# A vision transformer tower: maximum of the feed-forward values part by part, and another order of steps

### What does this kernel compute?

```python
def act_quant(x):
    scale = 127.0 / jnp.clip(jnp.max(jnp.abs(x), axis=-1, keepdims=True), 1e-05)
    return jnp.clip(jnp.round(x * scale), -128, 127) / scale

def bit_linear(x, w):
    xq = x + jax.lax.stop_gradient(act_quant(x) - x)
    wq = w + jax.lax.stop_gradient(weight_quant(w) - w)
    return jnp.einsum('bsd,hd->bsh', xq, wq)

h = bit_linear(x, w1)                                  # 256 -> 1024
h = depthwise_conv1d(h.transpose(0, 2, 1), conv_w, conv_b)   # 3 taps over the rows of an image
h = h.transpose(0, 2, 1)
h = jax.nn.silu(h)
return bit_linear(h, w2)                               # 1024 -> 256
```

### Which lines change?

`b_amax` on VectorE loses its reduction over all of `v`. Instead ScalarE writes the absolute value of each part, once its Silu is done, into a ring of four places that shares memory with `vq`, and VectorE takes a running maximum into `vmax`, seven steps per group, inside the loop over the parts. The list of steps gets another order.

```diff
-ORDER = ("b_spread:2 b_round:2 c_cols4:3 c_rt:3 a_pv:1 c_rank:3 a_pv2:1 b_f2:2 b_f2b:2 s_l1:1 a_out:1 "
-         "a_tok:0 a_tok2:0 s_bias:0 b_ln2:1 c_st3:2 b_norm2:1 c_ln3:2 s_fuse:0 b_q:1 "
-         "a_ln:0 c_slot:3 c_slot2:3 c_cols3:2 b_f1a:1 a_norm:0 c_yv:2 a_cols:0 s_tern:0 b_f1b:1 c_v:2 b_f1c:1 a_proj:0 "
-         "b_f1d:1 c_sc:2 a_proj2:0 a_prod:0 b_amax:1 c_pv:2 a_soft:0 c_ln4:2 ").split()
+ORDER = ("b_spread:2 b_round:2 c_cols4:3 a_pv:1 c_rt:3 a_pv2:1 b_f2:2 s_l1:1 c_rank:3 b_f2b:2 a_out:1 b_ln2:1 "
+         "a_tok:0 a_tok2:0 c_st3:2 b_norm2:1 c_ln3:2 b_q:1 c_slot:3 a_ln:0 c_slot2:3 c_cols3:2 b_f1a:1 "
+         "s_bias:0 b_f1b:1 a_norm:0 s_fuse:0 c_yv:2 a_cols:0 b_f1c:1 s_tern:0 c_v:2 b_f1d:1 a_proj:0 c_sc:2 "
+         "a_proj2:0 a_prod:0 b_amax:1 c_pv:2 a_soft:0 c_ln4:2 ").split()
...
+        vabs = vq[:].rearrange("p m t -> p (m t)").bitcast(F32).rearrange("p (j t) -> p j t", t=T)
...
-            f1_mm=8, deq=8, cact=8, cv1=8, cv2=8, silu=8, vmaxs=1, vT_ps=1, qs2=5, diag2=1, scb_ps=1,
+            f1_mm=8, deq=8, cact=8, cv1=8, cv2=8, silu=8, vab=8, vmaxs=7, vT_ps=1, qs2=5, diag2=1, scb_ps=1,
...
 # ScalarE, convolved(g, lo, hi)
-                    if m >= 3:
+                    if 3 <= m < HC + 3:
                         need(act, "cv2", g, m - 2)
                         if m == 3:
                             need(act, "vqs", g - 1)
                         inc(A(v[:, m - 3, :], yc[:, (m - 3) % RING, :], ACT.Silu), "silu")
+                    if m >= 4:
+                        j = m - 4
+                        need(act, "silu", g, j + 1)
+                        if j == 0:
+                            need(act, "f2_mm", g - 1)
+                        if j >= 4:
+                            need(act, "vmaxs", g, max(j - 4, 1))
+                        inc(A(vabs[:, j % 4, :], v[:, j, :], ACT.Abs), "vab")
...
-                convolved(g, HC, HC + 3)
+                convolved(g, HC, HC + 4)
...
 # VectorE, convolved(g, lo, hi)
-                    if m >= 3:
+                    if 3 <= m < HC + 3:
...
+                    if m >= 6:
+                        j = m - 5
+                        need(dve, "vab", g, j + 1)
+                        if j == 1:
+                            need(dve, "vT_ps", g - 1)
+                        else:
+                            need(dve, "vmaxs", g, j - 1)
+                        inc(d.tensor_tensor(vmax[:], vabs[:, 0] if j == 1 else vmax[:], vabs[:, j % 4], ALU.max), "vmaxs")
...
-                convolved(g, HC, HC + 3)
+                convolved(g, HC, HC + 5)
 
             def b_amax(g):
-                need(dve, "silu", g)
-                inc(d.tensor_reduce(vmax[:], v[:].rearrange("p m t -> p t m"), AX, ALU.max, apply_absolute_value=True), "vmaxs")
                 need(dve, "vT_ps", g)
```

### Where does the old version spend its time?

How to read it: one execution, slowest core, us unless ns; L and a number is a source line. 1 busy time by engine, 2 the same in 40 slices (tenths; PEclk the granted TensorE clock), 3 DMA queues, 4 the chain that set the end, 5 groups by cost and what they waited for, 6 DMA issues and landing times.

```text
span 441.6 us, 6583 instructions
## 1 busy us (share of the span) xinstructions
PE 332.8 (75%) x1788; PEld 270.0 (61%) x1789; DVE 282.7 (64%) x892; ACT 124.0 (28%) x254; POOL 122.1 (28%) x146
## 2 busy tenths in 40 slices
PE   0989696846989569898583836574648999999993
PEld 0676574545768358677462525452417999999992
DVE  3069456887789788797886687603713556666662
ACT  1013004810168010492101750011003333333320
POOL 7020014010320201382105502261330243444444
PEclk9988587775999558996557875686586999999998
DMA  8899982000099000013910201020112344444433
GB/s 276 305 313 335 336 257 85 1 0 1 1 370 447 28 1 1 0 42 106 323 49 4 53 0 30 0 56 21 25 41 73 50 73 62 71 73 74 69 48 36
DMA packets 32468, 45.67 MB, mean 103 GB/s; under 512 B 5965, under 2 KB 29690, under 8 KB 31802
## 3 DMA queue, kind: packets, MB, share of 16 engines
q1 hardware_dynamic: 23238, 37.11, 25.4%
q0 software_dynamic: 7968, 5.92, 9.3%
q10 hardware_dynamic: 1236, 2.33, 1.6%
HBM read 22.17 MB, written 23.14 MB: 103 GB/s over the span
## 4 chain that ended last, share of the span: by engine, by line
PE 34%; DVE 29%; DMA 15%; issue 12%; POOLq 4%; POOL 3%; ACT 2%; ACTq 1%; SPq 0%; DVEq 0%
DMA out_rows<-front,yrow 10%; PE psA L562 5%; DVE vmax L1181 4%; DMA inb<-in_inb 3%; PE psA L598 3%; PE psB L700 3%; POOLq L494 3%; PE psA L638 3%; PE psB L713 2%; DVE lnst L1021 2%; PE psB L721 2%; PE psB L745 2%; DVE v L1191 2%; POOL dispatched L480 2%; PE psB L667 1%
## 5 line engine op out<-in xcount | busy, mean ns | idle before, releaser
L500 POOL DMA_INDIRECT out_rows<-front,yrow x26 | 40.3, 1550 | 72.4 <-DVE front L1378 35.9
L789 PEld LDWEIGHTS psB<-xT,v 128*128 128x128 f32 x416 | 52.3, 198 | 3.0 <-ACT xT L967 1.7
L789 PE MATMUL psB<-xT,v 128*128 128x128 f32 x416 | 52.9, 282 | 0.9 <-ACT xT L967 0.9
L798 PE MATMUL psA<-mw,hpad 128*128 x208 | 49.5, 381 | 0.8 <-DVE hpad L1367 0.8
L432 POOL TENSOR_SCALAR lnv<-lnmv 111x3 f32<-111x3 f32 x16 | 3.8, 235 | 149.3 <-DVE lnmv L1024 149.3
L562 PE MATMUL psA<-tokw,front 128*111 128x256 f32 (+1 forms) x144 | 33.2, 391 | 11.7 <-DMA mw<-in_posr 11.7
L798 PEld LDWEIGHTS psA<-mw,hpad 128*128 128x128 f32 x208 | 37.5, 190 | 5.5 <-issue 1.4
L480 POOL DMA_INDIRECT dispatched<-xs,slotu x24 | 33.8, 1407 | 15.5 <-DVE slotu L1296 8.8
L562 PEld LDWEIGHTS psA<-tokw,front 128*111 128x111 f32 (+1 forms) x144 | 24.8, 173 | 18.9 <-issue 11.4
L1367 DVE TENSOR_SCALAR hpad<-psB,mb 128x128 f32<-128x128 f32 x104 | 29.3, 344 | 6.1 <-PE psB L789 5.2
L963 ACT ACTIVATE v<-mw 128x1024 f32 x26 | 27.5, 1057 | 18.6 <-issue 18.6
(11 more groups left out here) (239 smaller groups left out, 652.8 us busy)
## 6 DMA issues: line engine op xcount, KB each, us to landing
dispatched<-padrow SPq DMA_DIRECT2D x5, 2470.0 KB, 21.4
mw<-in_mw SPq DMA_DIRECT2D x2, 4096.0 KB, 18.3
front<-in_pat SPq DMA_DIRECT2D x4, 888.0 KB, 5.2
front<-dispatched SPq DMA_DIRECT2D x26, 130.0 KB, 2.3
out_rows<-padrow SPq DMA_DIRECT2D x1, 3328.0 KB
mw<-in_w1f SPq DMA_DIRECT2D x1, 1024.0 KB, 9.4
mw<-in_w2f SPq DMA_DIRECT2D x1, 1024.0 KB, 10.6
front<-in_mb SPq DMA_DIRECT2D x1, 1024.0 KB, 6.1
```

Of the source, the lines that this page charges most:

```text
L500: p.indirect_dma_start(out=out, out_offset=bass.IndirectOffsetOnAxis(ap=yrow[:, q:q + 1], axis=0), in_=yb[:, j, :], in_offset=None, comput ...
L789: ins = mm(psB[:, j, f * 128:(f + 1) * 128], w1s[:, j, c, f * 128:(f + 1) * 128], xbT[:, j, c, :], start=(c == 0), stop=(c == DC - 1))
L798: ins = mm(psA[:, 2 + j, 0:D], hTe[:, j, f, :], mw2[:, bass.ds(e, 1), f, :], start=(f == 0), stop=(f == FFC - 1))
```

### How long did it take before?

| | |
|---|---|
| median of 3 runs | 441.84 us (441.63 to 445.07) |
| the profiled execution, its own time | 443.42 us |
| its span in the profile | 441.6 us |
| TensorE matmul busy | 332.8 us (75%) |
| VectorE busy | 282.7 us (64%) |
| ScalarE busy | 124.0 us (28%) |
| GpSimd busy | 122.1 us (28%) |

### What happened to the run time?

The kernel now needs 1.0% less time.

The changed kernel takes 439.1 us (median of 4 runs, 436.87 to 441.19) against 442.0 us, where 436.0 us was forecast. The measured ratio is 0.9898, 95% interval 0.9859 to 0.9936, so it is 1.0% faster; the ratio is not the quotient of these two medians, which by itself would be 0.9934.

What follows compares the result with a forecast made beforehand. VectorE, nearly continuously busy, was taken as the bound in the stages touched. From 441.8 us, 3.5 (last group), 2.0 (order) and 0.5 (start) were subtracted, giving 435.8, forecast as 436.0 us, range 428 to 443.

Steps and rivals of the forecast that it cites:

- VectorE saves 8 us, a maximum costs 0.39 us: VectorE, per group: seven maxima at 0.39 us, 2.7 in all, replace the 4.70 us reduction, saving about 2.0 us, 8 in all.
- ScalarE has room for the absolute values, without reloads of its tables: ScalarE, per group: 32 absolute values of about 442 ns add 3.5 us, which fits if no function table is reloaded.
- The last group gains 3.5 us, because the reduction stands bare there: Last group, behind the convolution: only one Silu, absolute value and maximum trail the last part, so 3.5 us are gained.
- The other three groups gain nothing, because the score products hide the reduction: Other three groups: TensorE's 5.14 us of score products mostly hide the reduction, transposes wait only 0.92 us; no gain counted.
- The new order brings 1 us in each of two periods: Where attention's weighing and the routing steps both exist: weighing comes ahead of routing, gaining 1.0 us in each of two periods.
- The start gains 0.5 us, because the sums of the weights come earlier: Start of the kernel: the sums of the weights, for which TensorE waits 2.05 us, come about 0.5 us earlier.
- The strongest rival: Three periods: hidden parts before value matmuls and held query/key copies delay score products 2.5 us each, 443.5 us; no separate chance.

### Why was the prediction right in direction and too large in size?

The main cause of the measured 1.0% (medians 442.0 and 439.1 us, ratio 0.9898): the change gained nearly 9 us and gave 5.7 back in the second period (a period is the time from one group's token sums to the next group's). In the profiled executions the gains are 2.1 us at the start and 1.3 and 2.2 us behind the maxima of the third and fourth period, all three of which the new order alone brings too (2.4, 1.1 and 2.0), and 3.2 us in the last group, from the maximum with the order's help. The loss: in the second period TensorE waits 2.06 us for ScalarE to copy the queries behind its last absolute value, its granted clock falls from 1.00 to 0.50, and the attention's score products, 36 matmuls which stand ahead of the transposes of the maximum, take 7.68 us instead of 4.08. With matmuls whose result nobody reads put into that wait, the period shrank from 58.15 us to 54.95 (seven of them) and 55.26 (three). So about 3 us of the loss are the clock's; the rest is delay.

- *VectorE saves 8 us, a maximum costs 0.39 us.* Right where other work follows: VectorE starts the next instruction 0.37 to 0.39 us after a maximum. A maximum that follows the one before it at once starts only 0.92 us after it, since it waits for its result. VectorE's busy time fell by 6.8 us.
- *ScalarE has room for the absolute values, without reloads of its tables.* Right as to the tables: about 0.43 us each, nine table loads as before. But the last of them stand ahead of the copies of the queries, and in the second period TensorE waits for these.
- *The last group gains 3.5 us, because the reduction stands bare there.* Right: 3.23. With the old reduction cut to one part of eight, that stretch got 4.9 us shorter. The maximum with the old order brought only 1.3 us there, so the new order has a share in it.
- *The other three groups gain nothing, because the score products hide the reduction: the transposes wait only 0.92 us for it.* The step that failed is the term of zero for the group of the second period: it took the score products' time as given. It is not; it goes by the clock. That group lost 5.0 us up to the maxima and 0.7 behind them: its score products started 3.5 us later and took 3.6 us longer. The 0.92 us was read from one period; in the second and third the wait was 1.97 and 1.77 us, and cutting the reduction to one part brought 3.2, 1.3 and 1.7 us in the three groups, so it was mostly hidden in two of them only. That these two came out at nearly zero (0.2 us longer each) is a balance that the forecast did not name (see the rival below).
- *The new order brings 1 us in each of two periods.* Right in direction, too small: 1.3 and 2.2 us. Which of the moved steps brings it was not separated.
- *The start gains 0.5 us, because the sums of the weights come earlier.* That step came, with 0.46 us. The start gained 2.1 us all the same, because the first group's projections took 6.73 us instead of 8.40 and its score products 4.29 instead of 5.54, at a granted clock of 1.00 where the kernel before had 0.50 in part. This is no firm gain: in five profiles with the new order the start took 66.9 to 68.1 us four times and 71.2 us once, in five with the old order 69.9 to 70.2.
- *The strongest rival: the score products start 2.5 us later in three periods, 443.5 us.* The delay came: after the token sums they start at 20.7 us instead of 18.0 in the third and fourth period, 21.3 instead of 17.8 in the second. In the third and fourth it cost nearly nothing, since the wait for the reduction (1.77 and 0.92 us) is gone and TensorE does the score products in 4.08 us (4.29 and 5.14 before) and the transposes in 0.56 (0.98 before). There was no wait ahead of the score products in either kernel; in the kernel before the clock fell while they ran, in the changed one behind the transposes. Why it fell later was not tested, so this part of the balance counts as luck.

That the total was missed by only 3 us is luck in part, too: the start and the order brought 3.1 us more than their terms, against the 5.7 us of the second period.

What the prediction missed altogether is that neither half works alone. The maximum with the old order takes 454.75 us, 12 us more than before: TensorE finishes its projections while VectorE is still at the maxima, waits 2.89 to 3.56 us, and does the score products partly or wholly at half clock, in 6.3 to 7.6 us. With that wait filled by five idle matmuls it takes 447.5 us, and the score products 4.2 to 4.9. The order with the old reduction takes 441.8 us, no change, because it delays the second attention's scores and VectorE waits 3.3 us for them in the third and fourth period. Together, as the traces read, each fills the other's gap: the maxima go where VectorE would wait, and TensorE's later projections close the gap ahead of the score products. Moving the query and key copies ahead of the last absolute values opens that gap again in all three periods, and gives 447.9 us.

Left open: the filled kernel with the old order took 445 us in two of its runs and 450 in the other two. The trace is of a run of 445.05 us, 1.6 us more than the profiled execution before (443.42). In it the third and fourth period lose 2.0 and 2.4 us up to the maxima, because the score products start 3.4 and 3.7 us later, behind the maxima, while the transposes no longer wait for the reduction. No trace shows what the runs of 450 us lose.

### What carries over to other kernels?

When work is taken off one engine, ask what the other engines do in the time that comes free or is filled: here gaps of 1.9 to 3.6 us on TensorE made the 36 matmuls of the score products 1.5 to 1.9 times as long, which cost about as much as the gap itself once more. Read a duration of a matmul group together with the granted clock of its stretch before using it as a constant in a sum. And when a change of work comes with a change of order, price them together: alone they gave +2.6% and 0%, together -1.0%.

### What was unexpected of the hardware?

The granted clock fell after waits of 1.9 to 3.6 us on TensorE in every period that had one ahead of the score products or of the projections before them (seven periods of three kernels), so that 36 matmuls took 6.0 to 7.7 us instead of 4.1. Where TensorE waited 1.4 us, the same code took 4.29 us in one profile and 7.25 in another, which may be part of why the changed kernel's runs spread from 436.87 to 441.19 us. And it fell without any wait as well, within the score products themselves: in the fourth period they took 5.14 us before the change and 5.59 with the new order alone, with TensorE busy throughout the 2 us in which the clock fell.

A matmul of float32 with 320 columns took 0.55 us at the full clock and shows as two records of 0.27 us each; a filling sized by the record was twice too long.
